# Eight-core attention and FFN layer: the next head pair's projection handed out piece by piece inside the attention loop

### What does this kernel compute?

```python
q = x @ Wq.T
k, v = jnp.split(x @ Wkv.T, 2, axis=-1)      # 16 heads of 64
sim = jnp.einsum('bhid,bhjd->bhij', q * dh**-0.5, k)
sim = jnp.where(causal_mask, mask_value, sim)
e = jnp.exp(sim - m)
out = jnp.einsum('bhij,bhjd->bhid', e, v) / (e.sum(-1, keepdims=True) + eps)
x = layernorm(x + out @ Wo.T)
# then two layers of windowed attention and a gated FFN, and a last layernorm
```

### Which lines change?

`a_proj` becomes a generator: it yields after the Q part, after the K part, and after each of the 16 V tiles. Pair 0's projection is still run through in one go. Those of pairs 1 to 7 are given to the attention of the pair before, which takes one piece after the PV matmuls of each unit, ahead of the pending divisions. There are 18 pieces and 28 units in a head, so all lie in the first 18 units of the first head, its query groups 0 to 2. The weight transposes stay where they were. The debug variants run the generator through.

```diff
@@ st_partA
+        fd = None
         for p in range(9):
             if p < 8:
                 self.a_pair_weights(p)
-                self.a_proj(p)
+                fd = self.a_proj(p)
+                if p == 0:
+                    for _ in fd:
+                        pass
+                    fd = None
+            else:
+                fd = None
             if p >= 1:
-                self.a_attn(2 * (p - 1))
-                self.a_attn(2 * (p - 1) + 1)
+                self.a_attn(2 * (p - 1), feeder=fd)
+                self.a_attn(2 * (p - 1) + 1, feeder=fd)
+                if fd is not None:
+                    for _ in fd:
+                        pass
@@ a_proj
                              waits=[(self.c_ct, mmt)], inc=self.c_cv)
                 self.bank_free[tc] = (self.c_cv, ev)
+            yield
         for n in range(NT):
...
             self.bank_free[bidx] = (self.c_cv, ev)
+            yield
         self.proj_ready[p] = self.c_cv.v
         self.proj_done_ct[p] = self.c_ct.v
 
-    def a_attn(self, h):
+    def a_attn(self, h, feeder=None):
@@ a_attn
                                     t.matmul(b, lh, rh, start=st, stop=sp),
                                     waits=wn, inc=self.c_ct)
                     self.et_free[sbk] = (self.c_ct, nstop)
+                if feeder is not None:
+                    next(feeder, None)
                 if any(jc == 1 for jc in unit) and self._den_pending:
                     for fn in self._den_pending:
                         fn()
```

More of the change, by code:

```diff
@@ L1788, in build_nc @@
         mk.a_pair_weights(0)
-        mk.a_proj(0)
+        for _ in mk.a_proj(0):
+            pass
         mk.dbg("d_qt", mk.sb["ARA"][:, 0:2048], (128, 2048))
```

### Where does the old version spend its time?

How to read it: one execution, slowest core, us unless ns; L and a number is a source line. 1 busy time by engine, 2 the same in 40 slices (tenths; PEclk the granted TensorE clock), 3 DMA queues, 4 the chain that set the end, 5 groups by cost and what they waited for, 6 DMA issues and landing times.

```text
span 5646.1 us, 44242 instructions; the slowest of 8 cores (5592.2 to 5646.1 us)
## 1 busy us (share of the span) xinstructions
PE 3148.9 (56%) x12296; PEld 1224.7 (22%) x12296; DVE 1408.3 (25%) x3176; ACT 1305.0 (23%) x2749; POOL 196.6 (3%) x168
## 2 busy tenths in 40 slices
PE   5666567566562222443555897732245554777763
PEld 3222122122110001111112333310111111333323
DVE  5111012011014333111223222223312221422227
ACT  0222321322321111222332111111223334111100
POOL 0000000000000111111000000001100000000000
PEclk8655557555555555755556889965575555999985
DMA  3000000000002000399200333310000000233341
GB/s 86 6 6 6 0 6 6 0 6 2 0 0 73 13 8 0 37 102 97 26 1 24 107 123 111 108 46 8 0 8 8 1 1 1 83 108 108 105 148 60
DMA packets 147107, 231.91 MB, mean 41 GB/s; under 512 B 53376, under 2 KB 105024, under 8 KB 146496
## 3 DMA queue, kind: packets, MB, share of 16 engines
q1 hardware_dynamic: 43264, 177.56, 9.4%
q0 software_dynamic: 102976, 51.39, 8.5%
q10 hardware_dynamic: 640, 0.13, 0.0%
HBM read 263.59 MB, written 51.45 MB: 56 GB/s over the span
## 4 chain that ended last, share of the span: by engine, by line
PE 49%; ACT 15%; issue 12%; DVE 11%; DMA 10%; POOL 2%; ACTq 1%; SPq 0%; DVEq 0%; POOLq 0%
DMA ARW<-w1s 3%; PE PN L1373 3%; DMA STG<-mscr 3%; PE PA L1725 3%; ACT ET L678 3%; PE PA L1059 3%; PE PB L1059 3%; PE PA L1655 2%; ACT ET L1359 2%; PE PB L1725 2%; PE PB L1655 2%; PE PA L1663 2%; PE PB L1663 2%; PE PY L708 2%; PE PB L666 2%
## 5 line engine op out<-in xcount | busy, mean ns | idle before, releaser
L1373 PE MATMUL PN<-ET,ARB 128*65 128x512 bf16 x448 | 200.5, 447 | 344.9 <-ACT ET L1359 273.3
L1655 PE MATMUL PA<-ARB,ARW 128*128 128x512 bf16 x704 | 182.1, 405 | 147.3 <-DVE ARB L1620 129.6
L708 PE MATMUL PY<-ET,ARB 128*65 128x512 bf16 (+3 forms) x256 | 127.9, 577 | 184.3 <-ACT ET L678 137.1
L691 ACT ACTIVATE ET<-PA 128x512 bf16<-128x512 f32 (+1 forms) x128 | 69.6, 544 | 658.1 <-PE PA L649 658.1
L1059 PE MATMUL PA<-ARW,HSJ 128*128 128x512 bf16 x384 | 148.5, 556 | 127.3 <-ACT HSJ L1045 85.3
L1221 DVE TENSOR_REDUCE SM<-PA 128x1 f32<-128x640 f32 (+2 forms) x128 | 92.8, 725 | 500.2 <-PE PA L1209 295.6
L1359 ACT ACTIVATE ET<-PX 128x512 bf16<-128x512 f32 x224 | 109.9, 491 | 369.9 <-PE PX L1337 369.9
L1325 PE MATMUL PX<-STG,STK 65*128 65x384 bf16 x224 | 87.9, 393 | 187.2 <-DMA STG<-mscr 187.2
L1059 PE MATMUL PB<-ARW,HSJ 128*128 128x512 bf16 x384 | 143.0, 539 | 84.0 <-ACT HSJ L1045 84.0
L1151 PE MATMUL PA<-IDB,STG 128*128 128x128 bf16 x128 | 27.4, 265 | 291.2 <-DVE STG L1139 291.2
L1655 PE MATMUL PB<-ARB,ARW 128*128 128x512 bf16 x704 | 171.1, 387 | 19.3 <-DMA ARW<-w1s 19.1
(11 more groups left out here) (250 smaller groups left out, 5407.1 us busy)
## 6 DMA issues: line engine op xcount, KB each, us to landing
ARW<-w1s SPq DMA_DIRECT2D x176, 512.0 KB, 3.3
ARC<-w2s SPq DMA_DIRECT2D x64, 704.0 KB, 4.4
w1s<-w1i POOLq DMA_DIRECT2D x44, 512.0 KB, 36.2
w2s<-w2p POOLq DMA_DIRECT2D x16, 704.0 KB, 27.3
ARB<-x SPq DMA_DIRECT2D x2, 4096.0 KB, 18.6
y<-ARW SPq DMA_DIRECT2D x16, 512.0 KB, 2.6
ARW<-wqkv POOLq DMA_DIRECT2D x6, 1024.0 KB, 8.3
ARW<-wkv POOLq DMA_DIRECT2D x16, 256.0 KB, 3.9
```

The lines of the kernel that those rows point to most:

```text
L691: ss.activation(out=d, in_=b, func=AF.Exp, scale=1.0 / 8.0),
L708: t.matmul(b, lh, rh, start=st, stop=sp),
L1373: t.matmul(b, lh, rh, start=st, stop=sp),
L1655: t.matmul(b, lh, rh, start=st, stop=sp),
```

### How fast was the old version?

| what | value |
|---|---|
| time, median of 3 runs | 5674.31 us (5626.89 to 5687.18) |
| the profiled execution's own time | 5647.77 us |
| its span (core 5) | 5646.1 us |
| TensorE matmul busy | 3148.9 us (56%) |
| VectorE busy | 1408.3 us (25%) |
| ScalarE busy | 1305.0 us (23%) |
| mean granted TensorE clock | 0.650 |

### What was expected?

TensorE's in-order queue was taken to set this stage's time. Per projection, minus 2.8, plus 1.5, plus 7.5 and minus 1.5 us gave 4.7 us, 33 us in all on 5674 us; forecast 5700 us, range 5600 to 5750.

### What happened to the run time?

New time over old: 1.0052, so slower.

| | before | after |
|---|---|---|
| median of 42 runs each | 5673.76 us | 5689.98 us |
| ratio after to before, 95% interval | | 1.0052 (1.0028 to 1.0077) |
| the profiled execution's own time | 5647.77 us | 5688.48 us |
| its span, on its slowest core | 5646.1 us (core 5) | 5686.8 us (core 6) |
| stretch of the seven pairs, median of 8 cores | 1512.9 us | 1549.3 us |

The kernel is slower by 0.52%, which of 5673.76 us is 30 us (16 to 44 us). The ratio is taken between undisturbed runs, so it isn't that of the two medians. The last row is read from the traces of all eight cores: from pair 1's first weight transpose to the first matmul of the second output projection, which holds all that the change touches. It grew by 36.4 us, 5.2 us for each of the seven moved projections, and varied between cores by less than that (1509.6 to 1517.7 us before, 1546.0 to 1553.6 us after).

The account below looks back on a forecast made before the run.

Parts of the forecast that it names:

- The wait for the exponential isn't filled: In each attention unit the pull stands behind PV; the 1.38 us wait stays and the moved work is serial with it.
- What V loses: V matmuls, 7.7 us as one full-clock block, become sixteen pieces among waits; at half clock about 7.5 us more a projection.
- Early units faster: Two or three early attention units run faster in each moved projection, minus 1.5 us.
- Copies waited for: Next attention unit, not next projection step, waits for Q and K evictions; with a few V evictions, plus 1.5 us a projection.
- The denominator's wait: Ahead of the denominator's matmul, K piece covers 1.61 us, V pieces two later waits of 0.6 us; minus 2.8 us a projection.
- The sum: All terms over the seven moved projections: 4.7 us each, 33 us in all, on 5674 us.
- The way in which it could have ended faster: Pieces keep each pair's first 18 units at full clock, V loses nothing: about 5590 us; chance 0.2 for over 1% faster.

### Why the prediction held, and where it missed

The main cause of the loss of 0.52% is TensorE's half clock for the V matmuls. They ran as one dense block at full clock, and the change cut them into sixteen tiles among attention's waits, where the granted clock is 0.50: over the seven moved projections they take 104.8 us, not 53.8 us. With the V tiles handed out as one piece and everything else left as changed, they took 57.3 us, and the stretch that holds the change, from pair 1's first weight transpose to the second output projection, fell from 1549.3 us back to 1515.5 us, against 1512.9 us before; the kernel's ratio to before was 1.0000. With only the V tiles scattered, the stretch was 1545.6 us and the ratio 1.0049.

- **The wait for the exponential isn't filled.** The prediction said that the piece stands behind PV, hence behind the wait, and is serial with it. That held: PV waits for ScalarE 469.2 us before and 468.7 us after. With the pull moved ahead of PV alone, PV's wait fell to 351.7 us, but the V tiles now stood 70.3 us for ScalarE in its place, and the ratio was 1.0014. With the pull moved ahead of PV, and the V tiles put into banks that the running exponential doesn't read, the kernel was 1.1% faster than before (ratio 0.9891).
- **What V loses, plus 7.5 us a projection.** V's matmuls took 7.3 us more (104.8 less 53.8, over seven), but not all of that is the clock: as a price of the clock 7.5 us was too much by about a third. In the timeline after, what follows a V tile starts 0.86 us after it if it has 128 partitions, and 0.99 us after it if it has fewer, as most scores do. PV used to pay this 0.13 us, and what follows it now starts 0.14 us sooner. Thirteen of sixteen tiles are followed so, about 1.7 us a projection, which leaves an estimated 5.6 us for the clock.
- **Early units faster, minus 1.5 us.** This step failed. Scores and PV together fell by 11.3 us in seven projections, 1.6 us each, but the 0.14 us at the end of thirteen PVs, 1.8 us, explains that alone. The units behind the projection were already granted 0.99 before; the change moved that stretch ahead, to the units behind Q and K, and added nothing. Both mis-sized terms together come to 5.7 us, where 6.0 us had been put: the two errors cancel, and that the sum came out so near is in this part luck.
- **Copies waited for, plus 1.5 us.** Measured 10.3 us in seven, 1.5 us each: waits of 22.4 us at the projection's steps went, waits of 32.7 us at the scores came.
- **The denominator's wait, minus 2.8 us.** Measured 17.2 us in seven, 2.5 us each. The wait was 58.0 us before the change and 40.8 us after it; with the divisions put ahead of the pull it returned to 58.3 us.
- **The sum.** 4.7 us a projection was forecast and 5.2 us found. Seven times that is 36 us in the stretch, and the whole kernel lost 30 us (16 to 44 us). The sum of 33 us on 5674 us makes 5707 us, and 5700 us was forecast; the median measured is 5689.98 us.
- **The way in which it could have ended faster,** that the pieces keep the clock up through the first 18 units, didn't happen. Among the V tiles from the third on, TensorE was busy 32.04 of 46 us and the grant was 0.50.

### What carries over to other kernels?

On an in-order engine, work interleaved to fill a wait must be issued between the instruction that starts what is waited for (here the exponential) and the one that waits for it (here PV); behind the latter it left that wait as it was (468.7 us against 469.2 us). It must also not need the buffer that the wait is about: the same pieces in the wrong banks took 60.0 us more in the seven pairs (1505.2 against 1445.2 us). Before a dense block of matmuls is cut up, read its granted clock and that of the place it goes to; the difference, here a factor of nearly two on the V matmuls, has to be paid for by idle time that is really filled.

### What did the runs show of the hardware that was not expected?

The grant fell behind a single sparse unit. Between the Q and the K piece lies one unit, with TensorE busy 1.03 of 3 us at a grant of 1.00. The K piece after it, though dense, was granted 0.84 over 8.3 us in the pair read: its first matmuls start 0.43 us apart and the later ones 0.22 us, where in the block before the change, in the pair read there, the K part was granted 1.00. It varies by pair, and over all it is small, 1.8 us on Q and K in seven projections.

Where a 512-column matmul on 128 partitions is followed by one on 64, the follower starts 0.14 us later than where another on 128 follows (at half clock):

```profile
426.01 0.61 PE L720 MATMUL PX<-ET,ARB 128*65 128x512 bf16 x1 [0.89 <-ACT ET L703]
426.41 1.06 PE L597 MATMUL PA<-ARW,ARC 128*128 128x128 bf16 x8
```

are 0.40 us apart in the kernel after, and the same PV ahead of scores in the kernel before 0.54 us:

```profile
420.54 0.61 PE L708 MATMUL PX<-ET,ARB 128*65 128x512 bf16 x1 [0.89 <-ACT ET L691]
421.08 0.39 PE L637 MATMUL PA<-ARA 64*128 64x256 bf16 x1
```

Interleaving moves this cost from one line of the profile to another, so a line that got shorter by it is no gain. Why the step is there, these runs don't show.
